# An adaLN block pair on eight cores: the convolution row spread behind the centring, a given order for the first chunk, ScalarE tables loaded ahead of the waits, and new work orders

## The chip, the cores and the metric

One Trainium2 chip, all eight NeuronCores. Each core computes one of the eight sequences and shares nothing with the others. The metric is the device time of one launch in microseconds, taken at the slowest core. PE is TensorE's matmul stream and PEld its weight loads, DVE is VectorE, ACT is ScalarE, POOL is GpSimd, SP is SyncE, which here only issues DMAs.

## What is computed

Two transformer-like layers over x of shape (8, 1024, 128), every sub-block wrapped in a modulation that comes from a conditioning vector. Cut to what matters:

```
h = layernorm(x) * (1 + ca) + sa
# layer 0, "attention": a Mamba block
xs, z = split(h @ W_in.T)                 # 256 + 256 channels
u     = silu(depthwise_conv4(xs) + conv_b)
delta = softplus(proj(u) @ W_dt.T + b_dt);  B, C = 16 + 16 more columns of proj(u)
for t: state = state * exp(delta_t * A) + delta_t * B_t * u_t;  y_t = sum_n C_t[n] * state[n]
x = x + ga * layernorm((y + u * D) * silu(z) @ W_out.T + h)
# layer 0, feed-forward: 128 -> 512 gated (silu), two 512 x 512 layers (gelu), 512 -> 128
# layer 1, "attention": projection, layernorm, 32 gates, a block-of-16 recurrence, projection
# layer 1, feed-forward: top 2 of 8 experts, 128 -> 64 -> 128 each (gelu)
```

## The kernel before, in words

**Chunks, ticks, rests.** A core's 1024 tokens go through the Mamba part in three chunks of 256, 512 and 256 tokens (CHUNKS). The 16 states of a chunk are 16 ticks, 48 in all. For tick k, POOL makes delta*B*u into the state tile (L988, called dbu here), ACT makes exp(delta*A) into the PSUM bank da, one instruction per half of the channels (L800), DVE scans each half (L1104) and multiplies both halves by C (L1117, prod), PE spreads row C over the partitions (L606, c_all) and adds prod into y by transposing matmuls (L591). All that lies before the ticks of a chunk (centring in_centre, its root in_root, scaling in_scale, turning back in_spread, modulation in_mod, the convolution folded with the input projection conv_a and conv, u, z, dt, the softplus steps clip, soft, soft_ln and delta, then du and the B and C rows bc_*) is the table BEFORE; all that lies behind them is the table BEHIND, for four rests of 256 tokens: norms (turn, centre, square, root, scale, spread), the feed-forward (gate, gated, hidden1, hidden2, down), the second layer (gates, rec_in, rec, att_out) and the experts (logits, top, weights, exp_h, expert, combine).

**How the order is set.** Each entry of the two tables gives an engine, a step and one place for each chunk or rest. programs() (L177) sorts these places in with the ticks (a tick is three places wide), engine by engine, and each engine issues its list in order. So a step that waits holds up everything behind it on its engine. A place None leaves the step out. The tick of ACT makes da for the tick after the one that DVE scans (DA_AHEAD = 1); POOL runs three ahead.

**The start.** SP issues the loads (L508 to L514: constants, the first 256 tokens of x, W_in, the second weights, the rest of x, the rest of the modulation weights, the large weights); ACT issues the convolution row (4 KB), the vectors and the first two columns' modulation weights (L787 to L789). PE starts on filler matmuls, warm(WARM) with WARM = 6, which write a bank that nobody reads (L543). Then prepare_conv (L545) spreads the convolution row over the partitions by two matmuls of one row by 512 (L549), warm(2) follows, and the list: in_centre (L634), modulation of two columns (L536), warm(6), in_spread (L642), warm(6), dtx, the product of two weights (L557), and the four half convolutions of chunk 0 (L679). DVE in prepare_first multiplies the spread row by W_in into w_conv (L1052) before it does anything of chunk 0; the convolutions wait for w_conv and for h.

**The rest of the first chunk before.** PE goes on with z, bc, dt 0, outw (two more weight products), dt 1, modulation (ten columns), b_first twice (spreads of the first B rows, from which ACT fills b_sb, L873), and then in_centre of chunk 1. DVE does, ahead of its first scan, bc_rest, bc_cast, clip twice, outw (L1063 to L1066), delta twice, du and modulation (L1073 to L1090). ACT does both u, z, bc_f, bc_hi, a table load, soft, soft_ln twice, bc_mid, b_first, skip, b_first, and then da of tick 0. z of a chunk is a Silu.

**Tables.** Silu, Gelu, Exp/Tanh and Exp/Ln lie in four sets. The kernel names one by hand, at soft (L851); the others are put in by the compiler ahead of the activation that needs them.

Of the kernel before, what the change touches and what calls it, by code (L numbers as in the profile page):

```python
# [22 lines left out]
P = 128  # L23
# [13 lines left out]
TAPS = 4  # L37
# [21 lines left out]
def columns(parts):  # L59
# [24 lines left out]
WARM = 6  # L84
# [33 lines left out]
]  # L118
BEHIND = [
# [14 lines left out]
    ("S", ("gate", "all"), (74.8, 137.25, 122.714, None)), ("E", ("gated", 0), (76.25, 134.5, 123.5, 170)),  # L134
# [80 lines left out]
def softs(c, i):  # L215

    return ND + c if c else i + 1
# [1152 lines left out]
```

## Time and profile before

| | us |
|---|---|
| three runs: median (lowest, highest) | 282.08 (277.34, 282.9) |
| the profiled execution's own time | 276.01 |
| its span, slowest core (core 7) | 274.2 |
| spans of the other seven cores | 269.5 to 272.0 |
| PE busy | 235.5 (86%) |
| DVE busy | 186.7 (68%) |
| ACT busy | 175.7 (64%) |
| POOL busy | 116.5 (42%) |

Times in a row of the timeline are: start, duration (of all instructions merged into that row, from the first start to the last end), engine, line, operation, output<-input, shapes, count, and in brackets how long the engine sat idle before it and what released it. PE records of f32 matmuls come as two per matmul.

### The profile page before, as it was taken

The page shows a single profiled execution, that of the slowest core. Times are in us where ns is not written, and L with a number is a line of the kernel's source. Part 1 is how long each engine was busy: PE and PEld are TensorE (multiplying, and loading weights), DVE is VectorE, ACT ScalarE, POOL GpSimd, SP SyncE. Part 2 cuts the span into 40 slices and gives each one's busy share as a digit, 9 for nine tenths or more (in the row PEclk, how much of TensorE's full clock was granted, in tenths as well). Part 3 has the DMA queues.
Part 4 walks back from the last instruction along what each step waited for, and adds up shares of the span by engine and source line. Part 5 has one row for each costly group of instructions (what it writes and reads, how often), then busy time and mean ns, then how long its engine had stood idle before and what let it go on. Part 6 is the DMA issues. An engine that isn't in the chain of part 4 may idle for free.

```text
span 274.2 us, 4011 instructions; the slowest of 8 cores (269.5 to 274.2 us)
## 1 busy us (share of the span) xinstructions
PE 235.5 (86%) x1182; PEld 185.7 (68%) x1182; DVE 186.7 (68%) x377; ACT 175.7 (64%) x388; POOL 116.5 (42%) x144
## 2 busy tenths in 40 slices
PE   8999699995486568968887889999999999897795
PEld 5888485563355437857676668788888987665564
DVE  0216697669999989999989968763114168657643
ACT  2116755998897658998787798864466662663430
POOL 1100792958995899494547841010112321411100
PEclk9999559999589878999999999999999999858869
DMA  7993165117432431312011000000000000000001
GB/s 142 312 337 133 39 69 63 35 47 138 118 102 65 79 76 54 45 19 59 30 50 42 17 0 2 0 2 0 0 0 4 0 1 4 0 0 0 20 2 57
DMA packets 8327, 14.84 MB, mean 54 GB/s; under 512 B 1089, under 2 KB 5601, under 8 KB 8178
## 3 DMA queue, kind: packets, MB, share of 16 engines
q1 hardware_dynamic: 8016, 14.41, 22.4%
q10 hardware_dynamic: 290, 0.17, 0.3%
q8 instruction: 10, 0.16, 0.2%
q14 instruction: 11, 0.09, 0.1%
HBM read 13.99 MB, written 0.59 MB: 53 GB/s over the span
## 4 chain that ended last, share of the span: by engine, by line
PE 58%; DVE 20%; ACT 11%; issue 7%; POOL 3%; DVEq 0%; ACTq 0%; POOLq 0%
PE bank L626 17%; DVE state L1104 9%; PE bank L621 6%; PE da L626 5%; PE y L591 5%; PE bank L679 4%; DVE prod L1117 4%; PE da L543 3%; PE bank L634 3%; ACT da L800 3%; PE c_all L606 2%; ACT L924 2%; PE da L621 2%; ACT g L924 2%; PE y L549 1%
## 5 line engine op out<-in xcount | busy, mean ns | idle before, releaser
L988 POOL TENSOR_TENSOR state<-du,b_sb 128x512 f32<-128x512 f32 (+1 forms) x48 | 78.3, 1636 | 28.5 <-ACT b_sb L873 17.5
L1104 DVE TENSOR_TENSOR_SCAN state<-da,carry,state 128x512 f32<-128x512 f32 (+1 forms) x64 | 62.2, 1002 | 2.6 <-ACT da L800 2.3
L800 ACT ACTIVATE da<-delta,neg_a 128x256 f32<-128x256 f32 (+1 forms) x96 | 51.5, 545 | 18.9 <-DVE state L1104 17.9
L1117 DVE TENSOR_TENSOR prod<-state,c_all 128x512 f32<-128x512 f32 (+1 forms) x48 | 40.5, 844 | 5.9 <-DVE state L1104 2.8
L591 PE MATMUL y<-C,prod 128*128 128x128 f32 x256 | 39.5, 291 | 0.0
L591 PEld LDWEIGHTS y<-C,prod 128*128 128x128 f32 x256 | 33.5, 152 | 5.0 <-issue 2.2
L606 PE MATMUL c_all<-bc,sel_c 96*128 96x256 bf16 (+1 forms) x48 | 16.0, 334 | 22.0 <-DVE prod L1117 20.8
L626 PE MATMUL bank<-g,W 128*128 128x256 f32 x112 | 28.1, 401 | 1.0 <-ACT g L924 0.7
L1016 POOL TENSOR_SCALAR var<-var 128x2 f32<-128x2 f32 x20 | 4.4, 220 | 53.7 <-ACT xn L806 53.7
L626 PE MATMUL bank<-h,W 128*128 128x256 f32 x112 | 26.4, 381 | 0.7 <-ACT h L924 0.7
L626 PEld LDWEIGHTS bank<-g,W 128*128 128x128 f32 x112 | 21.7, 200 | 4.5 <-ACT g L924 1.1
L606 PEld LDWEIGHTS c_all<-bc,sel_c 96*128 96x128 bf16 x48 | 4.8, 100 | 29.3 <-issue 28.9
L1104 DVE TENSOR_TENSOR_SCAN state<-da,state 128x256 f32<-128x256 f32 x32 | 20.7, 676 | 5.1 <-ACT da L800 5.1
L621 PE MATMUL bank<-hc,W 128*128 128x256 f32 x76 | 23.4, 422 | 0.7 <-DVE h L1207 0.5
L626 PEld LDWEIGHTS bank<-h,W 128*128 128x128 f32 x112 | 20.5, 190 | 4.1 <-ACT h L924 1.0
L806 ACT ACTIVATE xn<-bank 128x128 f32<-128x128 f32 x36 | 9.5, 272 | 13.5 <-PE bank L634 13.5
L621 PEld LDWEIGHTS bank<-hc,W 128*128 128x128 f32 x76 | 14.8, 215 | 3.9 <-DVE h L1207 1.2
L1123 DVE TENSOR_TENSOR xc<-bank,rstd 128x256 f32<-128x256 f32 x14 | 5.9, 420 | 13.8 <-POOL rstd L1018 13.8
L679 PE MATMUL bank<-h,w_conv 128*128 128x256 f32 (+1 forms) x48 | 15.2, 450 | 0.0
L1018 POOL TENSOR_TENSOR rstd<-var,minus_half 128x2 f32<-128x2 f32 x20 | 14.3, 716 | 1.7
L1023 POOL TENSOR_TENSOR h<-h 128x256 f32<-128x256 f32 x4 | 3.4, 850 | 26.8 <-DVE h L1232 26.8
L930 ACT ACTIVATE g<-bank,V 128x256 f32<-128x256 f32 x26 | 11.6, 466 | 3.1 <-PE bank L621 2.4
(228 smaller groups left out, 429.5 us busy)
## 6 DMA issues: line engine op xcount, KB each, us to landing
b_sb<-b_rows SPq DMA_DIRECT2D x16, 256.0 KB, 4.4
b_sb<-b_rows SPq DMA_DIRECT2D x28, 128.0 KB, 3.7
W<-in_w SPq DMA_DIRECT2D x1, 3524.0 KB, 20.3
W<-in_w SPq DMA_DIRECT2D x1, 736.0 KB, 7.5
h<-in_wmod SPq DMA_DIRECT2D x1, 640.0 KB, 10.6
out<-x_in SPq DMA_DIRECT2D x4, 128.0 KB, 1.7
x_in<-in_x SPq DMA_DIRECT2D x1, 384.0 KB, 9.1
W<-in_w SPq DMA_DIRECT2D x1, 256.0 KB, 5.6
```

Of the source, the lines that this page charges most:

```text
L591: last = nc.tensor.matmul(y_of(c, j, d), prod[:, k % PRODS, d, j * P:(j + 1) * P], ident, start=False, is_transpose=True, stop=(n == NS - ...
L606: nc.tensor.matmul(c_all[:, 0:T], sel_c[:, n:n + 1].to_broadcast([SPLIT * 2 * NS, P]), bc3[:, t0:t0 + T], start=True, stop=True).then_inc( ...
L621: filled(nc.tensor.matmul(take(pe, name)[0:m, 0:T], lhs, rhs, start=True, stop=True), name)
L626: last = nc.tensor.matmul(o[0:m, 0:T], lhs, rhs, start=(k == 0), stop=(k == len(pairs) - 1))
L679: last = nc.tensor.matmul(o[:, 0:T], w_conv[:, k, i * P:(i + 1) * P], h_at(t0, T, TAPS - 1 - k), start=(k == 0), stop=(k == TAPS - 1))
L800: nc.scalar.activation(da[d][:, 0:T], delta[:, d, t0:t0 + T], ACT.Exp, scale=neg_a[:, d * NS + n:d * NS + n + 1]).then_inc(s["da"], 1)
L924: nc.scalar.activation(own(dst, r), own(dst, r), func).then_inc(sr[done], NM)
L930: nc.scalar.activation(own(dst, r)[:, i], o[:, 0:T], ACT.Identity if batched(r, kind) else func, scale=v(scale, i) if scale else 1.0).then ...
L988: nc.gpsimd.tensor_tensor(state[:, k % RING, :, 0:T], du[:, :, t0:t0 + T], b_sb[:, k % SPREADS, None, 0:T].to_broadcast([P, ND, T]), ALU.m ...
L1018: nc.gpsimd.tensor_tensor(rstd[:, tiles], var[:, tiles], minus_half[:, tiles], ALU.pow).then_inc(sr["r_rstd"], 1)
L1104: nc.vector.tensor_tensor_scan(tile, da[d][:, 0:T], tile, carry[:, n, d:d + 1] if c else 0.0, ALU.mult, ALU.add).then_inc(s["state"], 1)
L1117: nc.vector.tensor_tensor(prod[:, k % PRODS, :, 0:T], state[:, k % RING, :, 0:T], c_all[:, None, 0:T].to_broadcast([P, ND, T]), ALU.mult). ...
```

## The change

It does five things. (1) prepare_conv moves on PE from ahead of in_centre to behind the first modulation, and on DVE from prepare_first to behind in_scale of chunk 0. The fillers warm(2) and twice warm(6) go, the first becomes warm(7). (2) The view conv_row is written another way over the same storage. (3) A function table() in ACT's program names every table load, and the call stands ahead of the waits of the activation. (4) The places of chunk 0 are given anew. On PE: in_centre, in_spread, dtx, the convolutions, dt 0, dt 1, bc, b_first 0, in_centre of chunk 1, modulation, b_first 1, c_all of tick 0, outw, in_spread of chunk 1, z of chunk 0, conv_a 0 of chunk 1, c_all of tick 1, then one half convolution of chunk 1 to each tick. On DVE: clip, delta and du come first; bc_cast, bc_lo, modulation, in_scale of chunk 1 and outw now stand among the scans of ticks 0 and 1. On ACT: soft stands right behind u, skip, b_first 1 and in_mod of chunk 1 behind da of tick 1; z of chunk 0 with both u of chunk 1 stands behind da of tick 5 (both u and z of chunk 1 stood behind da of tick 8). (5) All other places are new too: the convolutions, u and z of chunk 2 move from the ticks of chunk 0 into those of chunk 1; both z of chunk 1 stand together; on DVE, rec_in and scale 3 of rest 0 and the four gated of rest 1 move from ahead of the last tick to behind it; the combine steps of the rests come in the order 0, 1, 2, 3 (before 0, 2, 1, 3), all later against the rest's other steps.

```
-WARM = 6
+WARM = 7
...
 BEFORE (three places: chunk 0, 1, 2)
-    ("E", "in_centre", (-3.5, 1.929, 9.5)), ("S", "in_square", (-3.938, 1.5, 21.5)),
+    ("E", "in_centre", (1.067, 1.8, 24.5)), ("S", "in_square", (-8.667, -0.333, 26.5)),
...
-    ("S", ("u", 1), (-3.75, 23.5, 52.5)), ("E", ("z", 0), (1.357, 20.5, 51.333)),
-    ("S", ("z", 0), (-3.688, 23.75, 53.5)), ("E", ("z", 1), (None, 34.333, None)),
+    ("S", ("u", 1), (-3.8, 14.75, 62.667)), ("E", ("z", 0), (4.6, 28.5, 76.333)),
+    ("S", ("z", 0), (14.25, 53.333, 76.5)), ("E", ("z", 1), (None, 37.5, None)),
...
-        conv_row = prod[0:1, 0].rearrange("p a b -> p (a b)")[:, 0:ND * TAPS * P]
+        conv_row = prod[0:1].rearrange("p k a b -> p (k a b)")[:, 0:ND * TAPS * P]
...
                 warm(WARM)
-                prepare_conv()
-                warm(2)
                 pe.wait_ge(ld["consts"], 16)
...
                         modulation(modp, 0, 2).then_inc(s["mod"], 1)
-                    if (phase, c, st) in (("before", 0, "in_centre"), ("before", 0, "in_spread")):
-                        warm(WARM)
+                        prepare_conv()
...
+                resident = [""]
+
+                def table(name, also=()):
+
+                    if resident[0] != name and resident[0] not in also:
+                        nc.scalar.preload_act_table_set(name)
+                        resident[0] = name
+
+                def table_of(func):
+
+                    if func == ACT.Exp:
+                        table("exp_and_others", ("natural_log_exp_and_others",))
+                    elif func == ACT.Tanh:
+                        table("exp_and_others", ("silu_and_others", "gelu_and_others"))
+                    elif func == ACT.Silu:
+                        table("silu_and_others")
+                    elif func == ACT.Gelu:
+                        table("gelu_and_others")
...
                         k, d = g + DA_AHEAD, third
+                        table_of(ACT.Exp)
                         act.wait_ge(s["neg_a"], 1)
...
                     elif kind == "u":
+                        table_of(ACT.Silu)
                         o = full(act, (c, ("conv", i)))
...
                     elif kind == "soft":
 
-                        if c or i == 0:
-                            nc.scalar.preload_act_table_set("natural_log_exp_and_others")
+                        table("natural_log_exp_and_others")
...
                 def prepare_first():
...
-                    prepare_conv(0)
-                    prepare_conv(1)
                     dve.wait_ge(s["mod"], 1)
...
                     {"tick": tick, "before": before, "behind": behind}[phase](c, st)
+                    if (phase, c, st) == ("before", 0, "in_scale"):
+                        prepare_conv(0)
+                        prepare_conv(1)
```

The same call of table_of stands ahead of z, gate, hidden1, hidden2, exp_h, gates, top and the conditioning vector's Silu; soft_ln calls table.

## Rows read from the trace of the kernel before

**Rows 1.** Stretches: length, busy PE, PEld, DVE, ACT, POOL, granted clock, DMA share, GB/s.
```profile
31.00:47.00 16.00, 13.28 (x56) 9.37 (x56) 14.68 (x25) 9.50 (x30) 10.91 (x13) 0.72 0.54 63
47.00:68.00 21.00, 18.05 (x86) 11.49 (x84) 15.76 (x26) 19.65 (x35) 15.97 (x20) 0.98 0.34 72
68.00:100.00 32.00, 20.42 (x114) 14.83 (x112) 30.65 (x30) 25.25 (x46) 26.90 (x24) 0.80 0.38 88
...
186.00:222.00 36.00, 36.00 (x196) 32.21 (x195) 8.72 (x29) 19.80 (x56) 6.52 (x14) 1.00 0.00 1
222.00:254.00 32.00, 28.50 (x122) 21.50 (x120) 22.52 (x84) 15.66 (x48) 6.37 (x11) 0.84 0.00 1
```
**Rows 2.** Timeline of core 7, start to first convolution: one DMA issue, then PE.
```profile
0.98 2.93 PE L543 MATMUL da<-ones 128*128 128x128 f32 x12 [0.98 <-POOL ones L957]
...
1.63 0.45 ACTq L789 DMA_DIRECT2D h<-in_wmod  x1
...
3.84 3.78 PE L549 MATMUL y<-prod,ones 1*128 1x512 f32 x4
...
8.56 1.06 PE L634 MATMUL bank<-C,x_in 128*128 128x128 f32 x4
9.42 0.85 PE L536 MATMUL da<-cond,h 128*128 128x1 f32 x4
10.13 2.78 PE L543 MATMUL da<-ones 128*128 128x128 f32 x12
12.75 0.38 PE L642 MATMUL bank<-C,xc 128*128 128x128 f32 x2
...
14.30 1.89 PE L557 MATMUL c_all<-W 128*128 128x256 f32 x8
16.03 3.62 PE L679 MATMUL bank<-h,w_conv 128*128 128x256 f32 x16
```
**Rows 3.** DMA issues: size and us from issue to landing of the first modulation weights.
```profile
h<-in_wmod ACTq DMA_DIRECT2D x1, 128.0 KB, 5.8
```
**Rows 4.** Timeline of PE on core 0.
```profile
8.60 0.98 PE L536 MATMUL da<-cond,h 128*128 128x1 f32 x4 [1.68 <-DMA h<-in_wmod]
```
**Rows 5.** Timeline, 22 to 31 us: a table load, DVE's work ahead of its first scan.
```profile
22.19 1.28 ACT L851 ACT_TABLE_LOAD   x1
23.48 0.23 ACT L853 ACTIVATE neg_a<-V 128x32 f32<-128x32 f32 x1
24.61 0.41 DVE L1063 COPY w_outc<-y 128x256 f32<-128x256 f32 x1
...
25.15 0.40 DVE L1066 CAST sel_g<-C 24x512 bf16<-24x512 f32 x1
...
26.98 0.16 DVE L1073 TENSOR_SCALAR bank<-bank 128x4 f32<-128x4 f32 x1
...
28.23 0.15 DVE L1090 TENSOR_SCALAR vec<-bank 128x1 f32<-128x1 f32 x1
...
30.95 0.69 DVE L1104 TENSOR_TENSOR_SCAN state<-da,state 128x256 f32<-128x256 f32 x1 [2.56 <-ACT da L800]
```
**Rows 6.** Timeline, 29 to 46 us: PE at either level, a tick with a half convolution.
```profile
29.74 2.08 PE L634 MATMUL bank<-C,x_in 128*128 128x128 f32 x8
...
44.40 1.88 PE L679 MATMUL bank<-h,w_conv 128*128 128x512 f32 x4
44.66 0.69 DVE L1117 TENSOR_TENSOR prod<-state,c_all 128x512 f32<-128x512 f32 x1 [0.40 <-DVE state L1104]
```
**Rows 7.** Groups of ACT's instructions by line and shape: da, table loads.
```profile
L800 ACT ACTIVATE da<-delta,neg_a 128x256 f32<-128x256 f32 x64 | 29.7, 474 | 11.5 <-DVE state L1104 10.6
L800 ACT ACT_TABLE_LOAD x9 | 11.5, 1283 | 1.0 <-DVE state L1104 0.9
```
**Rows 8.** Timeline, 62 to 73 us: POOL and DVE at the change to chunk 1.
```profile
62.69 2.36 POOL L1004 TENSOR_TENSOR delta<-delta,skip 128x1024 f32<-128x1024 f32 x1 [3.15 <-ACT skip L859]
...
70.61 2.46 DVE L1104 TENSOR_TENSOR_SCAN state<-da,carry,state 128x512 f32<-128x512 f32 x2
```

More of the change, by code:

```diff
@@ L93 @@
 BEFORE = [
[24 rows of a table removed]
[24 rows of a table added]
 ]
 BEHIND = [
[14 rows of a table removed]
-    ("S", ("gate", "all"), (74.8, 137.25, 122.714, None)), ("E", ("gated", 0), (76.25, 134.5, 123.5, 170)),
[33 rows of a table removed]
-    ("S", ("exp_h", 3), (212, 229, 221, 236)), ("S", ("exp_h", "all"), (213, 230, 222, None)),
[5 rows of a table removed]
[14 rows of a table added]
+    ("S", ("gate", "all"), (77.8, 149.5, 120.5, None)), ("E", ("gated", 0), (79.25, 146.25, 121.5, 181)),
[33 rows of a table added]
+    ("S", ("exp_h", 3), (211, 225, 221, 237)), ("S", ("exp_h", "all"), (213, 226, 231, None)),
[5 rows of a table added]
 ]
@@ L836, in before @@
                     elif kind == "z":
+                        table_of(ACT.Silu)
                         o = full(act, (c, st))
@@ L857, in before @@
                     elif kind == "soft_ln":
+                        table("natural_log_exp_and_others")
                         act.wait_ge(s["exp_dt"], softs(c, i))
@@ L922, in behind @@
                             if batched(r, kind):
+                                table_of(func)
                                 act.wait_ge(sr["pre"], of(r, "pre", pres(r, kind) + NM))
@@ L925, in behind @@
                         else:
+                            if not batched(r, kind):
+                                table_of(func)
                             o = full(act, (r, st))
@@ L933, in behind @@
                     elif kind == "gates":
+                        table_of(ACT.Tanh)
                         if r == 0:
@@ L941, in behind @@
                     elif kind == "top":
+                        table_of(ACT.Tanh)
                         act.wait_ge(sr["gap"], of(r, "gap", 1))
@@ L947, in behind @@
                         nc.scalar.activation(own(g_sb, r), o[0:SPLIT * EXPERTS, 0:T], ACT.Copy).then_inc(sr["gs"], 1)
+                table_of(ACT.Silu)
                 act.wait_ge(ld["vecs"], 16)
```

146 rows, old and new, of tables (BEFORE, BEHIND) are left out of this document.

## The prediction

> **What bounds the kernel now.** I read the stretches first. From 31 to about 154 us the scan sets the pace: in the stretch from 68 to 100 DVE is busy 30.65 of 32 us while PE is busy 20.42 [rows 1]. In the first chunk that is looser. From 31 to 47 nobody is full (DVE 14.68 of 16, PE 13.28, at a mean granted clock of 0.72), and from 47 to 68 ACT is the fullest, 19.65 of 21, with PE at 18.05 and DVE at 15.76 [rows 1]. From 186 to 222 PE is busy all of 36 us and DVE only 8.72: the feed-forwards of the rests, a pure PE bound. From 222 to 254 PE still has 28.50 of 32, at a granted clock of 0.84 [rows 1]. Then the timelines: a start of 31 us in which no scan runs (its beginning stands in [rows 2]). So three things can move the end: the time at which the scans of the first chunk run, what holds them up later, and how much of PE's work is left once the scans are through. Time gained early is kept, since behind it comes DVE-bound and then PE-bound work; time gained on ACT or POOL alone is not.
>
> **The start: convolution row and fillers.** On core 7 the fillers run from 0.98 to 3.91, 12 records, 0.24 us each, the row's matmuls from 3.84 to 7.6, in_centre from 8.56 and the first modulation from 9.42; in_spread then stands at 12.75 [rows 2]. With the row behind, PE has warm(7), 14 records by 0.24 = 3.4 us, to 4.4, then in_centre to about 5.5. The modulation can't follow: its weights are issued at 1.63 and land 5.8 us later, at 7.4 [rows 2, 3]; on core 0 PE sat idle 1.68 us for them and started only at 8.60 [rows 4]. So: modulation 7.5 to 8.35, the row's matmuls 3.78 us at the pace of [rows 2], to 12.1. in_centre's root and scaling lie beside that (in_centre's end to in_spread was 12.75 - 9.62 = 3.1 us before, with 5.5 + 3.1 = 8.6 now) and are hidden. in_spread thus stands at 12.1 in place of 12.75. Hiding the row gains 0.65 us and no more, since the wait for the modulation weights was underneath it. On DVE the two multiplications into w_conv end less than 1 us behind the row and are covered by dtx.
>
> Behind in_spread the second warm(6) goes: dtx started at 14.30 and can start at 12.5, 1.8 us earlier [rows 2]. Here I chose, since it depends on the level of PE's clock. The filler and centring records run at 0.21 to 0.24 us per 128 columns up to 12.75, and from 14.30 dtx's eight records of 256 columns take 1.73 us from start to start: 0.216 for twice the columns. That is the step from 1.2 to 2.4 GHz, and ahead of it lay fillers, in_centre, the modulation and fillers again from 7.6 on; the row's matmuls and the fillers ahead of them had not brought it. In the new order PE idles from 5.5 to 7.4 and then has only single columns and the row until 12.1. I take it that PE is at 1.2 GHz then and runs about as long at it as it did from 7.6 to 12. in_spread, dtx and 16 convolution records are 0.2 + 1.73 + 3.46 = 5.4 us at 2.4 GHz [rows 2]. From 12.1, with 4.3 us at half pace (costs 2.15 us): 12.1 + 5.4 + 2.15 = 19.65. The convolutions ended at 19.65 before [rows 2]. **Term 1: 0**, bounds -2.5 (2.4 GHz from in_spread on) and +3.2 (1.2 GHz through all of it: 12.1 + 10.8 = 22.9). I take the middle since the level rose at some time within the work before too.
>
> The Trainium skill ("TensorE: Matmul & The Clock Gate", Part 1) says that the gated half rate is the default and that sustained activity releases it. By that rule the fillers were doing a job, and taking 14 out speaks against the change. The trace agrees so far as it goes: only after a stretch of full matmuls did the records shorten.
>
> **From the convolutions to the fourth tick.** dt comes first now, soft's table load stands right behind u and lies beside dt (1.28 us that was in line at 22.19 [rows 5]), z (1.0 us on PE, 0.6 on ACT) is gone from here, and on DVE outw and modulation no longer stand ahead of du and the first scan. Counting through the engines' lists I get du done at 25.9, b_first at 25.9, dbu 0 at 27.3 and the first scan at 27.4, against 30.95 [rows 5]: 3.5 us earlier. But the 2.56 us that DVE waited there were its slack, and what it did before now stands among the first scans: outw from 24.61 to 25.55, modulation's 12 instructions from 26.98 to 28.38 [rows 5], bc_cast 0.3, together 2.6 us. in_scale of chunk 1 also waits for a square that ACT makes only after bc_mid, and bc_lo now holds scan 1 of tick 0 for 1.3. By the same count the scan of tick 3 starts at about 37 as before, 37.2. **Term 2: -0.3**, bounds -2.6 (all of the moved work fits in waits) and +1.5.
>
> **The rest of the first chunk.** A tick with a half convolution of 512 tokens costs PE 1.72 for it (1.88 with the last one's drain) plus 0.43 and 0.11 for prod and C: 2.27 us, and DVE waits 0.40 in it [rows 6]. Four such ticks stand now in ticks 1 to 4, where they stood in 4 to 8. At 29.74 in_centre's records take 0.25, so PE is at 1.2 GHz there; the mean clock of 0.72 up to 47 says that it stays low half of that time [rows 1, 6]. I count one and a half of the halves at 3.4 in place of 1.72, which holds the early scans up by 2.5 us. Against that u of chunk 1 comes about 2.3 us earlier, and it is ACT that paces what follows. ACT then has three ticks of da more behind the block (3 x 0.95 [rows 7]) and in_square 2 (0.8), less z (0.6): nothing won, nothing lost. The change to chunk 1 needs soft_ln, then POOL's delta from 62.69 and du and dbu behind it, some 7 us, to the scan at 70.61 [rows 8]; soft and soft_ln hold their places against the ticks. **Term 3: -0.5**, bounds -2.5 and +5.
>
> **Table loads.** A load takes 1283 ns wherever it stands [rows 7]. The nine ahead of da sat behind idle time of 1.0 us in all, so at most that much wait can be shared with a load by calling it earlier [rows 7]. From the lists, 25 loads become 24, since the Exp/Ln set now serves the da behind soft_ln. z of chunk 2 shares a set with gate; z of chunk 0 needs none of its own, as it stands with u of chunk 1. While ACT loads, a da stands behind, but at 3.6 us a tick DVE mostly doesn't see it. **Term 4: -0.5**, bounds 0 and -2.
>
> The Trainium skill ("ScalarE: Activation LUTs", What ACT_TABLE_LOAD costs) adds 1.38 us of drain to 1.28 of load, 2.66 per switch; by that the load saved would be worth that much of ACT's time. The trace disagrees: the activation behind the load at 22.19 starts at 23.48, 1.29 later [rows 5].
>
> **The PE-bound end.** I summed the records that stand in PE's list behind tick 40, about where PE becomes the bound, at 0.108 us per 128 columns [rows 2]: 89.0 us before, 88.3 now, and DVE has one scaling less ahead of it (0.4). What moved beyond the last tick (four gated of rest 1, rec_in) goes where DVE has 27 of 36 us free [rows 1]. **Term 5: -1.1**, bounds -3 and +3, from the 3.5 us that PE idles between 222 and 254 and the clock of 0.84 there [rows 1]: all combines stand later, which leaves more to put into the waits of rest 3's recurrence, but fewer steps lie right behind its gates.
>
> **Sum.** 0 - 0.3 - 0.5 - 0.5 - 1.1 = -2.4 us. The profiled execution took 276.01 (span 274.2), so 273.6 on its own scale. The median of the three runs is 282.08, 6.1 above it; the difference taken off it gives 279.7, and that is the forecast. A set of runs like the profiled one would lie near 273.6, and the range has to hold that too. A measurement of this kernel tells about 2%, 5.6 us, from no change; by my sum the change is not seen.
>
> **The rivals.**
> *A, PE warm early.* warm(7) and in_centre make an unbroken 4.4 us against 2.9, so PE may rise to 2.4 GHz at about 4 to 5 us and keep it over the row. Then the row takes 1.9, in_spread stands at 10.3, and the convolutions end by 15.9: -3.7. With the halves of chunk 1 at full pace as well, another -2.5. Against it: the idle 1.9 us behind in_centre, and on core 0 a modulation record run of 0.98 us behind such a pause, no faster than core 7's 0.85 [rows 2, 4]. Sum with terms 4 and 5: 282.1 - 7.8 = 274.3.
> *B, the slower one: the low clock under the convolutions of chunk 1.* They are issued in order in front of c_all of ticks 1 to 4, so each half at 1.2 GHz holds its tick at 3.4 + 0.85 + 0.2 = 4.5 us against DVE's 1.8. It decides if all four run low, that is if PE's waits between them for in_mod and prod keep the clock down past tick 4: 4 x (4.5 - 2.27) = 8.9 us later, of which about 2.3 is the head start of u. Then ACT's block starts 6.6 later and the whole loop with it. With terms 2 and 5: 282.1 + 6.6 - 1.4 = 287.3. For it speaks the 0.72 [rows 1]; against it that the same matmuls, once they came back to back, ran at 2.4 GHz at 44.40 [rows 6].
> *C, the end is better filled.* The 3.5 us of idle and the lost clock between 222 and 254 both go, some 3.5 + 0.16 x 32 = 8.6 at most, half of it 4.3: 282.1 - 1.3 - 4.3 = 276.5, just at the edge.
> *D, the tables do nothing.* If the compiler's loads already stood ahead of the last wait, term 4 is 0: 280.2. Inside the likeliest case.
>
> **How the numbers follow.** My sum with D 0.50 (its own range 276 to 283), A 0.18, B 0.15, C 0.17. Faster by over 2% is A and half of C, 0.26 with a little of the first; slower by over 2% is B less its weaker half and some of the first case's upper end, 0.18. The range reaches from 271 (A, or my sum on the profiled execution's scale) to 287 (B).
>
> **What would show it.** In the new profile: in_spread at about 12 us on core 7 with the modulation just behind 7.4; dtx's eight records lasting over 3 us (right) or 1.9 (rival A); the convolutions' end at 19 to 20.5; the first scan near 27.5 and that of tick 3 near 37; the first scan of chunk 1 at 68 to 71; 24 table loads of 1.28; PE busy through 186 to 220. A scan of chunk 1 behind 73 would be B, one before 67 would break terms 1 to 3; a gain behind 186 of over 3 us breaks term 5.

## The result, and the profile after

| | before | after |
|---|---|---|
| runs on the same chip: median us (lowest to highest, number) | 277.37 (273.66 to 288.49, 20) | 274.41 (273.28 to 275.5, 20) |
| ratio after to before, 95% interval | | 0.9937 [0.9912, 0.9962] |
| the profiled execution's own time | 276.01 | 274.68 |
| span of the slowest core | 274.2 | 272.9 (core 6) |
| mean of the eight spans | 270.9 | 270.6 |

The kernel is 0.6% faster by the ratio: the interval lies below 1, but the gain is well inside the 2% that a measurement tells from no change. The forecast was 279.7 us, with a gain of 2.4. The three runs shown with it had a median of 282.08, and twenty have 277.37: the forecast's base was 4.7 us too high. In some executions of every kernel here the cores of one die show a lower granted clock and run longer; the ratios leave these out, and e5 below, whose profile fell in such an execution, has none.

The stretches of the slowest core after (columns as in [rows 1], which are of core 7):

```profile
31.00:47.00 16.00, 16.00 (x58) 10.73 (x59) 11.87 (x32) 8.44 (x24) 10.87 (x13) 0.72 0.47 59
47.00:68.00 21.00, 16.40 (x74) 9.88 (x73) 16.92 (x29) 19.00 (x37) 14.07 (x18) 0.92 0.46 80
68.00:100.00 32.00, 22.86 (x134) 18.51 (x132) 31.41 (x34) 26.10 (x44) 25.31 (x21) 0.84 0.27 76
186.00:222.00 36.00, 35.70 (x186) 30.43 (x185) 11.88 (x30) 20.92 (x61) 8.36 (x17) 1.00 0.00 1
222.00:254.00 32.00, 27.54 (x143) 21.79 (x141) 22.12 (x91) 18.41 (x55) 7.13 (x12) 1.00 0.00 1
```

Two rows differ in kind from [rows 1]. From 31 to 47 PE is busy all 16 us (before 13.28), and DVE, which should be scanning, has 11.87 (before 14.68): a new PE bound sits in the first ticks. From 222 to 254 PE works less (27.54 against 28.50) at a granted clock of 1.00 against 0.84.

To put places on it I took, on every core of each profiled execution, the time of the first scan of some ticks (96 scans of the state, two to a tick); the table has the mean of the eight cores, in us. "Low" is how much of the last segment had a granted clock of one half. The ratios are of the slowest core, over all runs of a kernel, and e1 to e14 are the experiments of the next section.

| kernel | start to tick 3 | 3 to 16 | 16 to 40 | 40 to 47 | 47 to end (low) | mean span | ratio to before |
|---|---|---|---|---|---|---|---|
| before | 36.7 | 33.4 | 83.7 | 23.6 | 93.5 (9.5) | 270.9 | 1 |
| after | 40.2 | 30.5 | 84.9 | 20.9 | 94.1 (3.4) | 270.6 | 0.9937 |
| e1 tables | 36.5 | 33.5 | 82.2 | 23.5 | 90.2 (2.1) | 266.0 | 0.9823 |
| e2 start | 37.1 | 33.3 | 83.8 | 23.6 | 92.6 (7.0) | 270.5 | 1.0088 |
| e3 orders | 39.6 | 30.5 | 84.9 | 20.9 | 94.1 (3.4) | 270.1 | 0.9933 |
| e4 row first | 37.7 | 30.5 | 84.8 | 20.9 | 94.1 (3.4) | 268.0 | 0.9896 |
| e6 old orders, row | 35.4 | 33.3 | 82.0 | 23.5 | 91.6 (5.4) | 265.8 | 0.9773 |
| e7 b_first | 40.6 | 30.5 | 85.5 | 20.9 | 94.1 (3.9) | 271.7 | 1.0001 |
| e8 mixed orders | 38.4 | 30.5 | 93.7 | 23.5 | 91.1 (4.7) | 277.2 | 1.0259 |
| e9 filled end | 37.2 | 33.5 | 83.6 | 23.6 | 90.8 (3.1) | 268.7 | 0.9855 |
| e10 e4, filled end | 38.1 | 30.5 | 84.8 | 20.9 | 93.1 (0) | 267.3 | 0.9831 |
| e11 loads behind | 36.7 | 33.4 | 82.6 | 23.6 | 91.6 (4.8) | 267.9 | 0.9843 |
| e12 30 loads | 38.3 | 36.2 | 85.0 | 23.5 | 91.7 (5.3) | 274.7 | 1.0175 |
| e13 C first | 37.0 | 34.8 | 85.4 | 20.9 | 93.1 (0) | 271.1 | 0.9969 |
| e14 e6, filled end | 35.7 | 33.2 | 81.9 | 23.5 | 91.1 (3.6) | 265.3 | 0.9750 |

The first two lines hold the whole result: +3.5 to tick 3, -2.9 to tick 16, +1.2, -2.7, +0.6. Two gains and three losses cancel in the mean span, which moves by 0.3 us. The slowest core moves by more, 274.2 to 272.9: in before it is core 7, with 17.1 us of low clock in its end, and in after every core has 3.4 there.

**The start.** The slowest core after, timeline of PE:

```profile
8.81 0.98 PE L536 MATMUL da<-cond,h 128*128 128x1 f32 x4 [2.66 <-DMA h<-in_wmod]
9.73 3.77 PE L549 MATMUL y<-prod,ones 1*128 1x512 f32 x4
13.43 0.69 PE L642 MATMUL bank<-C,xc 128*128 128x128 f32 x2
13.91 3.62 PE L557 MATMUL c_all<-W 128*128 128x256 f32 x8
17.33 4.68 PE L679 MATMUL bank<-h,w_conv 128*128 128x256 f32 x16
```

Against [rows 2], dtx takes 3.62 us in place of 1.89, so PE was at 1.2 GHz through it and into the convolutions (4.68 against 3.62). On this core the modulation could start at 8.81, when its weights had landed (6.81 to 9.05 by core, mean 8.05), and the row, now in line behind them, moved everything by it. The convolutions of chunk 0 end at 20.2 (mean; 18.2 to 22.0 by core), before at 19.7.

**The first ticks.** The same core and view, PE first and then DVE:

```profile
34.09 0.39 PE L606 MATMUL c_all<-bc,sel_c 96*128 96x256 bf16 x1
34.28 1.06 PE L566 MATMUL y<-C,W 128*128 128x128 f32 x4
35.13 0.63 PE L569 MATMUL y<-C,W 128*128 128x128 f32 x2
35.56 1.06 PE L642 MATMUL bank<-C,xc 128*128 128x128 f32 x4
36.41 1.91 PE L687 MATMUL bank<-W,h 128*128 128x256 f32 x4
38.12 2.79 PE L679 MATMUL bank<-h,w_conv 128*128 128x512 f32 x4
40.75 0.27 PE L606 MATMUL c_all<-bc,sel_c 96*128 96x256 bf16 x1
...
29.24 0.69 DVE L1127 TENSOR_TENSOR_SCAN state<-da,state 128x256 f32<-128x256 f32 x1 [0.69 <-POOL state L1013]
...
41.54 0.69 DVE L1140 TENSOR_TENSOR prod<-state,c_all 128x512 f32<-128x512 f32 x1 [2.36 <-PE c_all L606]
42.14 1.26 DVE L1127 TENSOR_TENSOR_SCAN state<-da,state 128x256 f32<-128x256 f32 x2
```

The first scan starts at 29.24 (mean 27.4, before 30.3). Then C of tick 1, the second L606, stands on PE behind outw, in_spread, z and the first half convolution of chunk 1: from 34.28 to 40.75, mostly at 1.2 GHz (2.79 for the convolution, 1.88 in [rows 6]). DVE waits 2.36 us for it with the product of tick 1 and does the scan of tick 3 only behind that. On core 7 of after the convolution runs at full pace, and DVE still waits:

```profile
35.11 1.88 PE L679 MATMUL bank<-h,w_conv 128*128 128x512 f32 x4
36.83 0.27 PE L606 MATMUL c_all<-bc,sel_c 96*128 96x256 bf16 x1
...
37.61 0.69 DVE L1140 TENSOR_TENSOR prod<-state,c_all 128x512 f32<-128x512 f32 x1 [1.34 <-PE c_all L606]
```

Its tick 3 comes 20.0 us behind the end of its convolutions 0, core 6's 20.1, so the low clock of this one convolution does not set the delay alone. The early scans are given back within three ticks, and then some: ticks 0 to 2 take 12.7 us in the mean, before 6.5.

### The profile page after: what moved, and what is told of

Read it like the earlier page. It is cut to its first block, busy times and chain, and to the rows that moved or that the text cites. A ratio compares the mean times of both kernels' runs of the same rounds, so it can differ in the third digit from the quotient of the medians.

```text
span 272.9 us, 3959 instructions; the slowest of 8 cores (268.0 to 272.9 us)
## 1 busy us (share of the span) xinstructions
PE 233.7 (86%) x1156; PEld 182.7 (67%) x1156; DVE 187.1 (69%) x377; ACT 173.7 (64%) x387; POOL 117.7 (43%) x144
## 4 chain that ended last, share of the span: by engine, by line
PE 52%; DVE 16%; ACT 13%; issue 8%; POOL 6%; DMA 3%; ACTq 1%; DVEq 0%; POOLq 0%
PE bank L626 16%; DVE state L1127 6%; PE bank L621 4%; DVE prod L1140 4%; PE da L626 4%; PE y L591 3%; PE bank L679 3%; ACT da L817 3%; ACT L789 3%; POOL state L1013 3%; PE bank L634 3%; DMA h<-in_wmod 3%; PE c_all L626 3%; PE c_all L606 2%; PE bank L687 2%
## 5 line engine op out<-in xcount | busy, mean ns | idle before, releaser
L591 PE MATMUL y<-C,prod 128*128 128x128 f32 x256 | 40.1, 295 | 0.0
L606 PE MATMUL c_all<-bc,sel_c 96*128 96x256 bf16 (+1 forms) x48 | 15.9, 331 | 20.5 <-DVE prod L1140 20.5
L626 PE MATMUL bank<-g,W 128*128 128x256 f32 x128 | 30.0, 382 | 1.1 <-ACT g L944 0.7
L626 PEld LDWEIGHTS bank<-g,W 128*128 128x128 f32 x128 | 23.7, 190 | 5.3 <-ACT g L944 1.3
L606 PEld LDWEIGHTS c_all<-bc,sel_c 96*128 96x128 bf16 x48 | 4.7, 99 | 29.1 <-issue 28.6
L626 PEld LDWEIGHTS bank<-h,W 128*128 128x128 f32 x112 | 21.2, 195 | 2.9 <-ACT h L944 0.2
L621 PE MATMUL bank<-hc,W 128*128 128x256 f32 x66 | 19.3, 401 | 1.4 <-DVE h L1230 1.4
L679 PE MATMUL bank<-h,w_conv 128*128 128x256 f32 (+1 forms) x48 | 17.3, 498 | 0.0
L823 ACT ACTIVATE xn<-bank 128x128 f32<-128x128 f32 x30 | 8.0, 272 | 11.5 <-PE bank L634 11.4
L621 PEld LDWEIGHTS bank<-hc,W 128*128 128x128 f32 x66 | 11.5, 198 | 4.1 <-DVE h L1230 2.2
```

The source lines that it names most:

```text
L591: last = nc.tensor.matmul(y_of(c, j, d), prod[:, k % PRODS, d, j * P:(j + 1) * P], ident, start=False, is_transpose=True, stop=(n == NS - ...
L606: nc.tensor.matmul(c_all[:, 0:T], sel_c[:, n:n + 1].to_broadcast([SPLIT * 2 * NS, P]), bc3[:, t0:t0 + T], start=True, stop=True).then_inc( ...
L621: filled(nc.tensor.matmul(take(pe, name)[0:m, 0:T], lhs, rhs, start=True, stop=True), name)
L626: last = nc.tensor.matmul(o[0:m, 0:T], lhs, rhs, start=(k == 0), stop=(k == len(pairs) - 1))
L679: last = nc.tensor.matmul(o[:, 0:T], w_conv[:, k, i * P:(i + 1) * P], h_at(t0, T, TAPS - 1 - k), start=(k == 0), stop=(k == TAPS - 1))
```

## The experiments

**e1, e2, e3: one part of the change each, on the kernel before.**

```
e1  + table(), table_of() and their calls ahead of the waits, the conv_row view; nothing else
e2  + warm(7), no other fillers; prepare_conv behind modulation (PE), behind in_scale (DVE)
e3  + the new BEFORE and BEHIND; nothing else
```

> The kernel before, with only the table loads named by hand ahead of the waits (old start, old orders). Theory 1, the loads are not on the path: 24 loads in place of 25, each still 1.28 us, and a ratio to before between 0.997 and 1.003. Rival, the loads carry the measured gain: ratio near 0.994, and DVE's idle time ahead of its scans (released by da) falls by over 1 us.

> The kernel before, with only its start changed: warm(7), the row's matmuls behind the first modulation, no other fillers, the multiplications into w_conv behind in_scale. Theory 1, the row now waits under the modulation weights' DMA and PE runs dtx and the first convolutions at 1.2 GHz: the convolutions of chunk 0 end 0.3 to 1 us later than before in the mean of the cores, spread by over 2 us between cores, and the whole comes out at 1.000 to 1.006. Rival, the shorter start carries the gain: convolutions end earlier, ratio near 0.994.

> The kernel before, with only the two tables of places replaced (old start with its fillers, automatic table loads). Theory 1, the orders carry all of the gain and the new start costs some of it back: ratio 0.988 to 0.994, convolutions of chunk 0 end at 19 to 20.3 us on all cores, first scan near 27. Rival, the orders give nothing by themselves: ratio 0.998 to 1.002.

e1: 270.79 us against 276.0, ratio 0.9823 [0.9766, 0.9881]. e2: 277.69, 1.0088 [1.0051, 1.0125]. e3: 274.32, 0.9933 [0.9892, 0.9973]. The orders alone give the whole change. The start alone costs. In the mean of its profile this hardly shows (its segments up to tick 47 differ from before's by 0.4 us at most, and the end is shorter), but on its slowest core it does: core 4, with a span of 276.5, has the latest convolutions (21.5) and 17.1 us of low clock in its end. The tables alone, which my theory had at nothing, give nearly three times what the change gives. On top of the new orders they give nothing: from tick 3 on the segments of e3 and after agree within 0.1 us, and the 0.6 between them at tick 3 is the start's. So the question was why the tables are worth 1.8% in the old orders and nothing there. The groups of ACT's table loads by line, first e3, then e1, each on one core:

```profile
L800 ACT ACT_TABLE_LOAD x8 | 10.3, 1283 | 0.3 <-DVE state L1104 0.2
L924 ACT ACT_TABLE_LOAD x6 | 7.7, 1283 | 0.3
L851 ACT ACT_TABLE_LOAD x3 | 3.8, 1283 | 0.1
L839 ACT ACT_TABLE_LOAD x3 | 3.8, 1283 | 0.1
L930 ACT ACT_TABLE_LOAD x2 | 2.6, 1283 | 0.0
L950 ACT ACT_TABLE_LOAD x1 | 1.3, 1283 | 2.1 <-issue 2.1
L834 ACT ACT_TABLE_LOAD x1 | 1.3, 1283 | 0.0
```

```profile
L792 ACT ACT_TABLE_LOAD x24 | 30.8, 1283 | 2.5 <-issue 2.1
```

Both have 24 loads, and so has after. The new orders had already taken out the twenty-fifth, with the loads left to the compiler; table() found nothing more to save there. In the old orders it did. ACT of core 4, kernel before and then e1:

```profile
114.76 1.28 ACT L859 ACT_TABLE_LOAD   x1
116.06 0.63 ACT L859 ACTIVATE skip<-skip 128x512 f32<-128x512 f32 x1
...
117.06 1.28 ACT L800 ACT_TABLE_LOAD   x1
118.36 0.69 ACT L800 ACTIVATE da<-delta,neg_a 128x512 f32<-128x512 f32 x1
```

```profile
115.03 1.28 ACT L792 ACT_TABLE_LOAD   x1
116.33 0.63 ACT L881 ACTIVATE skip<-skip 128x512 f32<-128x512 f32 x1
...
117.22 0.68 ACT L820 ACTIVATE da<-delta,neg_a 128x512 f32<-128x512 f32 x1
```

da comes 1.14 us sooner in this place, though the load ahead of skip stands 0.27 later, and the tick there takes 3.48 us in place of 4.22. From tick 16 to 40 e1 is 1.4 us shorter than before; the rest of it lies in other ticks.

**e5, e11, e12: the place of the loads, or their number?** e5 and e11 are one kernel: e1, with each load moved behind the waits of its activation; e5 has no ratio, and e11 is its repeat. e12 keeps the loads ahead, but loads the Exp set anew though the Exp/Ln set, which has Exp too, is there.

```
e5, e11                                       e12
-  table_of(ACT.Exp)                          -  table("exp_and_others", ("natural_log_exp_and_others",))
   act.wait_ge(...)                           +  table("exp_and_others")
+  table_of(ACT.Exp)
```

> The kernel before with the 24 hand-named table loads of e1, but each placed behind the waits of its activation (soft's first stands where it stood). Theory 1, the gain of e1 comes from sharing waits with loads: the stretch from the scan of tick 16 to that of tick 40 goes back from 82.2 to about 83.3 us, the ratio to before lies at 0.994 to 1.000. Rival, it comes from the one load fewer and from what follows of it: the stretch stays near 82.5 and the ratio at 0.980 to 0.988.

> The same kernel as e5, whose one profile was of a run in which the cores of one die were disturbed: the 24 loads of e1, each behind the waits of its activation and not ahead of them. Theory 1 (most of what the tables give is the 25th load, 1.28 us in the chain of the scans at 117 us, and with it where the clock's low stretches fall): 0.985 to 0.992. Theory 2 (the loads' place ahead of the waits is what gives it): 0.998 to 1.002.

> The kernel of e1 with the loads ahead of the waits, but with the table of exponentials loaded anew although the one for the logarithm (which has the exponential too) is there, so with 25 loads or more. Theory 1 of e11 (the load less counts): the 1.28 us at 117 us come back, and the scan of tick 40 follows that of tick 16 after 83.0 to 83.7 us (82.2 in e1), time 0.990 to 1.000. Theory 2 (the place counts): like e1, 82.2 us and 0.982.

e11: 271.66, ratio 0.9843 [0.9788, 0.9899], which can't be told from e1. e12: 281.09, ratio 1.0175 [1.0105, 1.0246]. ACT's table loads in e11, then in e12:

```profile
L792 ACT ACT_TABLE_LOAD x24 | 30.8, 1283 | 6.0 <-issue 2.1 <-PE bank L621 1.6 <-PE bank L626 1.0
```

```profile
L792 ACT ACT_TABLE_LOAD x30 | 38.5, 1283 | 2.6 <-issue 2.1
```

In e11 the loads sit behind 6.0 us of ACT's idle time, in e1 behind 2.5, and it hardly matters: 0.4 us from tick 16 to 40. (e11's end is 1.4 us longer than e1's, with 2.7 more of it low.) e12 has six loads more than e1 (the table goes to and fro between da and the softplus steps), and its tick 47 comes at 183.0, e1's at 175.8: 7.2 us for 7.7 us of loads. The delay falls where the loads are: 1.8 us to tick 3 with one load more ahead of the first scan, 2.7 from 3 to 16 with three, 2.7 from 16 to 40 with two. Neither theory had counted on six. The number counts, nearly at full price in this part of the kernel; the place counts for little. The Trainium skill ("ScalarE: Activation LUTs", What ACT_TABLE_LOAD costs) puts 2.66 us on each switch, drain included; six of them would be 16.0, and the run shows 7.2.

**e4, e6, e7: the row ahead of the wait, in either order.**

```
e4 (after), e6 (e1 with e2's start)           e7 (e4)
+  prepare_conv()                             -  E b_first 1: 1.933    +  E b_first 1: 1.75
   pe.wait_ge(s["cond"], 1)                   -  S b_first 1: 2.5      +  S b_first 1: -3.05
   pe.wait_ge(ld["wmod0"], 16)
   modulation(modp, 0, 2).then_inc(...)
-  prepare_conv()
```

> The changed kernel, with the row's matmuls on PE between in_centre and the wait for the first modulation weights. Theory 1, on a core the start is set by the landing of these weights and then 3.8 us of row: with the row under that wait, the convolutions of chunk 0 end at 17.5 to 19 us on all cores (18.2 to 22.0 in the changed kernel), and the whole is 1.5 to 3 us shorter than the changed kernel, ratio to before 0.983 to 0.989. Rival, the scans of the first chunk are held by PE's low clock in ticks 1 to 5 and not by the start: the convolutions end earlier but the scan of tick 5 stays near 44, ratio near 0.993.

> e1 (old orders, tables named ahead of the waits) with warm(7), no other fillers, and the row's matmuls between in_centre and the wait for the first modulation weights, as in e4. Theory 1, start and orders add up: convolutions of chunk 0 end near 17.8 us in the mean of the cores (19.5 in e1), scan of tick 16 near 68.3, and if the end stays as in e1 the ratio to before is 0.972 to 0.979. Rival, what is won early only moves PE's low stretches: the scan of tick 16 is early, but the stretch from tick 47 to the end grows from 90.2 to over 92, ratio 0.982 or above.

> e4 (changed kernel, row first) with the second b_first ahead of the ten modulation columns on PE and right behind bc_hi on ACT. Theory 1, the second b_first behind the modulation's 3.5 us and behind skip on ACT is what held POOL's third product and so the scans of ticks 2 and 3: the scan of tick 3 goes from 37.7 to 34 to 36 us, ratio to before 0.980 to 0.987. Rival, the order of PE behind it (in_spread, z and half a convolution at 1.2 GHz ahead of C of tick 1) holds the ticks: tick 3 moves by less than 1 us, ratio 0.988 to 0.992.

e4: 272.38, ratio 0.9896 [0.9852, 0.994]; its convolutions end at 17.8 where after's end at 20.2, and its tick 3 comes 2.5 earlier. The row now fills the wait for the weights. The ratio is just above the range that I expected (0.983 to 0.989). e6: 270.35, 0.9773 [0.9717, 0.9829]; beside e1 its tick 3 is 1.2 earlier. e7 went the wrong way: 275.2, 1.0001 [0.9976, 1.0025]; its tick 3 is 2.9 later than e4's, and 0.9 of that is there when its convolutions end. In its trace the first half convolution of chunk 1 ran at 1.2 GHz or nearly so on six cores (3.3 to 3.6 us). PE on core 4 of e7:

```profile
37.06 3.55 PE L679 MATMUL bank<-h,w_conv 128*128 128x512 f32 x4
40.45 0.27 PE L606 MATMUL c_all<-bc,sel_c 96*128 96x256 bf16 x1
```

b_first was not what held tick 3: POOL could begin its third product at 31.04 (core 6 of e4: 33.05), and C of tick 1 still came at 40.45, with DVE 2.63 us idle for it.

**e13: C ahead of chunk 1's work** (e10, below, with two places changed).

```
-  E z 0: 4.6,  E conv_a 0 of chunk 1: 4.8    +  5.1 and 5.2   (C of tick 1 stands at 5)
```

> The kernel of e10 with two places of TensorE's list changed: z of chunk 0 and the first convolution of chunk 1 stand behind the product of C for tick 1 (slots 5.1 and 5.2), not ahead of it (4.6 and 4.8). Theory 1 (tick 3 was 3.0 us late in after because the matmul of C for tick 1 stood behind these two at 1.2 GHz, 1.9 and 2.8 us of them, and the product on VectorE waited 2.36 us for it): scan of tick 3 from 38.1 us to 36.0 to 37.0, tick 16 up to 1 us earlier, time 0.979 to 0.983. Theory 2 (the wait moves to the second half of b_first, which ScalarE copies at 32 to 34 us): tick 3 stays at 38, time 0.983.

PE on core 1 of e13, and last DVE's product of tick 2:

```profile
36.00 0.37 PE L612 MATMUL c_all<-bc,sel_c 96*128 96x256 bf16 x1 [1.18 <-DVE prod L1147]
36.16 1.92 PE L693 MATMUL bank<-W,h 128*128 128x256 f32 x4
37.87 2.91 PE L685 MATMUL bank<-h,w_conv 128*128 128x512 f32 x4
...
41.49 1.88 PE L685 MATMUL bank<-h,w_conv 128*128 128x512 f32 x4
43.21 0.28 PE L612 MATMUL c_all<-bc,sel_c 96*128 96x256 bf16 x1
...
43.59 0.69 DVE L1147 TENSOR_TENSOR prod<-state,c_all 128x512 f32<-128x512 f32 x1 [4.46 <-PE c_all L612]
```

C of tick 1 is out before them, at 36.00, and tick 3 comes 1.1 us sooner in the mean (37.0), though the convolutions 0 of this profile end 0.8 later than e10's. Tick 2 itself goes from e10's 3.7 us to 1.8: the wait for C of tick 1 is shown to cost the 1.9 between them. Ticks 0 and 1 stay as long as in after (5.6 and 3.5, before 2.2 and 1.8). And C of tick 2 now stands behind two half convolutions, so that tick 3 takes 6.6 us in place of 2.3, and tick 5 comes at 45.8 in place of 42.7. The time I expected was missed: the ratio went to 0.9969 [0.9938, 1.0], from e10's 0.9831. The wait was moved and grew.

**e8: the new order of the first steps with the old one of the rests** (e4, with before's BEHIND).

> e4 (changed kernel, row first) with the old table of what lies behind the ticks. Theory 1, the loss of the new orders against e1 in the ticks of chunks 1 and 2 (84.8 us from tick 16 to tick 40 in place of 82.2) lies in the new places behind the ticks: this stretch takes 82 to 83.5, and the ratio to before is 0.975 to 0.984. Rival, it lies in chunk 2's convolutions, u and z, which now share chunk 1 with the feed-forward of rest 0: the stretch stays at 84.5 or more.

282.89, ratio 1.0259 [1.0197, 1.032]. Tick 3 to 16 is as in after, 30.5; then one tick, 25 to 26, takes 14.4 us on every core, where e4's longest (26 to 27) takes 6.9. So the run can't tell its two theories apart; it shows that one of the new tables doesn't work with the other's old form.

**e9, e10, e14: fillers in the end.** By the table, e1 gained 3.3 us behind tick 47, where PE has the same records as before. The stretch from tick 47 to the end, one line each of: before, core 6; e1, core 6; e1, core 5:

```profile
178.30:272.00 93.70, 85.34 (x423) 69.80 (x421) 47.74 (x173) 46.26 (x130) 14.60 (x28) 0.95 0.02 7
```

```profile
176.70:266.20 89.50, 80.33 (x423) 66.22 (x421) 47.64 (x173) 45.80 (x130) 14.55 (x28) 1.00 0.02 7
```

```profile
172.20:266.80 94.60, 86.47 (x423) 70.66 (x421) 47.77 (x173) 46.20 (x130) 14.54 (x28) 0.93 0.02 7
```

The same 423 records take PE 80.33 us at 1.00, 85.34 at 0.95 and 86.47 at 0.93, and the stretch follows: 89.5, 93.7, 94.6. In before a row of the stretches at the low level reads 256.00:262.80 on core 6, PE 6.37 of 6.80 busy, granted clock 0.50. What PE did just ahead is a number of short waits, here on core 0 of before:

```profile
241.18 0.44 PE L642 MATMUL c_all<-C,xc 128*128 128x128 f32 x2 [1.11 <-DVE xc L1123]
...
245.75 1.99 PE L626 MATMUL da<-g,W 128*128 128x256 f32 x8 [0.74 <-DVE g L1305]
...
248.74 0.70 PE L621 MATMUL da<-h,W 128*128 128x256 f32 x2 [0.99 <-DVE h L1255]
...
253.17 0.66 PE L642 MATMUL bank<-C,xc 128*128 128x128 f32 x2 [1.27 <-DVE xc L1123]
```

```
+  for _ in range(n): nc.tensor.matmul(y[0][:, 0:P], ones[:], ones[:], start=True, stop=True)
e9 (before), e14 (e6):  n = 4, 3, 4, 5 ahead of spread 3 of rest 3, combine of rest 0,
                        att_out and spread 4 of rest 3
e10 (e4):               n = 6, 2, 2 ahead of att_out, centre 4 and weights of rest 3
```

> The kernel before, with 16 filler matmuls (128x128, into a bank that nothing uses any more) in the four waits of TensorE that the trace of before shows between 240 and 253 us (1.11, 0.74, 0.99 and 1.27 us idle). Nothing else is changed, so no step is earlier by its order. Theory 1 (what separates the tails of the kernels is mostly the stretches at the low clock between 233 and 262 us: 9.4 us of them in before and 93.5 us from the scan of tick 47 to the end, 0.4 us of them and 89.5 us on seven cores of the kernel with only the table loads changed): the low stretches there go, tail at 89.5 to 91 us, time 0.985 to 0.992 of before. Theory 2 (the tail is set by its chain of steps and the low stretches fall beside it): tail stays at 93 to 94 us, time 1.00; if the fillers only stand in the way, up to 1.005.

> The kernel after with the row matmuls ahead of the modulation's wait (0.9896 of before), and 10 fillers in the wait for h ahead of the last att_out (1.72 us idle), the one ahead of the last centre 4 (0.58) and the one ahead of the last weights (0.50). Theory 1: the low stretch of 3.4 us at 250 to 254 us goes, the tail goes from 94.1 to about 92.4 us (by the kernels with the old orders, whose tail is 91.5 us with 3.4 us of it and 89.5 with 0.4), time 0.982 to 0.986. Theory 2: tail stays at 94.1, time 0.99.

> The kernel of e6 (orders of before, 24 table loads ahead of their waits, row matmuls behind the fillers and ahead of the modulation) with the 16 fillers of e9 in the end. Theory 1 (the low stretches of the end go): tail from 91.6 to 89.6 to 90.5 us, time 0.970 to 0.977. Theory 2 (e6 had its good share of undisturbed ends already): tail 91.6, time 0.977.

e9: 272.06 against 276.23, ratio 0.9855 [0.9794, 0.9917], with no step of the kernel changed. Its core 1, with the fillers among the 455 records, and then e10's core 0:

```profile
177.30:266.90 89.60, 84.36 (x455) 70.24 (x453) 47.68 (x173) 46.12 (x130) 14.56 (x28) 1.00 0.02 7
```

```profile
174.70:267.70 93.00, 86.19 (x450) 70.39 (x449) 49.92 (x177) 48.57 (x138) 16.42 (x30) 1.00 0.02 7
```

Not every core of e9 is spared (0 to 7.4 us low), but the mean end is 2.7 shorter. e10: 271.21, 0.9831 [0.9774, 0.9888], its end 93.1 in place of 94.1, with nothing low on any core; the interval overlaps e4's, so the gain in time is not shown. e14: 268.75, 0.975 [0.9708, 0.9792], the fastest of all, though from e6 it can't be told, and its ends are only 0.5 shorter.

## Why the prediction was off

**Base.** The gain was forecast at 2.4 us; the medians differ by 2.96 and the ratio says 1.75. The forecast of 279.7 is 5.3 above the 274.41 measured, and the step that failed most is the last of the sum, "the median of the three runs" as the base: 282.08, where twenty runs have 277.37, 4.7 too high. The profiled execution, 276.01, was the better base, and the text knew that a set of runs near it would lie at 273.6 (it lies at 274.4). That the total gain came near is luck. Measured by the segments that its terms stand for, the mean span moves by 0.5 + 3.0 - 2.9 + 1.2 - 2.1 = -0.3 us and not by -2.4; most of the measured gain is the slowest core's, and no term was about that.

**Term 1** (end of the convolutions 0): measured +0.5, inside the bounds. The step that missed a little is the start of the modulation behind its weights, put at 7.5 and measured at 8.05 in the mean, 9.05 at the latest. The lower bound, too, was mis-summed: 12.1 + 5.4 is 17.5, 2.15 ahead of 19.65 and not 2.5. That PE would run at 1.2 GHz through dtx was right (3.62 us), and with it rival A falls.

**Term 2** (-0.3, bounds -2.6 and +1.5): **wrong, +3.0** (tick 3 moved from 36.7 to 40.2 in the mean, 0.5 of it being term 1's; the text had it at about 37). The first scan came as counted, 27.4. What failed is the step behind it: I counted what DVE does among the first scans and not what PE does between C of tick 0 and C of tick 1. Those rows were priced, but one part on, in term 3. By e13 the wait for C is worth 1.9 us; e7 speaks against b_first. The other 1.1 or so lies in ticks 0 and 1, and its cause stays open.

**Term 3** (-0.5): measured -2.9, beyond the bound by 0.4. The -0.5 did not follow from its own figures either: 2.5 of delay less 2.3 of head start is +0.2. Tick 16 stands at 70.7, as forecast (68 to 71), so terms 1 to 3 together gave +0.6 where the text had -0.8. Most of terms 2 and 3 is one thing, cut in two: the ticks that held the half convolutions later are free of them now. This is rival B in its weak form: the halves stand in front of C, as it said, but only the first ran low, and not on every core (1.88 to 2.79 us; the next have 1.88), and the price was about 3 us and not 8.9.

**Term 4** (-0.5, 25 loads to 24): **wrong for this kernel**, where the tables add nothing to the new orders (e3 0.9933, after 0.9937), and too small in the old ones, where the load less (1.4 us from tick 16 to 40) and an end with less low clock, at which nothing in the edit aimed, gave 1.8%. The count of 24 was right, its cause was not: the new orders alone have 24, with the loads left to the compiler. From tick 16 to 40 the change cost 1.2 us in place of a gain, and e3 has that loss too, so it is the orders'. By the first scans of the ticks it lies at the start of chunk 2: from tick 32 to 40 after takes 22.7 us, before 20.2, while from 16 to 32 it is 1.2 shorter. Which step makes it I did not settle. Rival D was right about the time of this term, by another reason than its own.

**Term 5** (-1.1): measured -2.1 from tick 40 to the end, inside the bounds, but for another reason. At a granted clock of 1.00, the old orders take 23.5 + 89.5 = 113.0 us there (e1's best cores), the new ones 113.9 (e10, whose fillers are in it). By these two the orders cost 0.9 us there, and the other 3.0 of the gain came with 6.1 us less at the low clock (9.5 to 3.4). That was the clock's half of rival C; PE's idle time between 222 and 254 stayed (4.46 us of 32 on core 6, before 3.50 on core 7). The rows of [rows 1] are of core 7, which had 17.1 us of low clock in its end, where the others had 4 to 10: the clock of 0.84, read from the slowest core, was that core's alone (0.94 to 1.00 on the others).

## What to carry to other kernels

When steps move, count each engine's queue between two operands that one instruction of the bound engine needs: here PE's, between C of one tick and the next. Before a part is costed, see whether another part of the change has its gain already (the loads: 25 before, 24 with the orders alone). And try small independent work, or fillers, where the matrix engine waits several times in a row ahead of a stretch at the low clock: here 16 fillers in four waits of 0.7 to 1.3 us gave 1.5%, the new orders 0.7%.

## What the runs showed of the hardware

With the same PE records, the time from tick 47 to the end varies from core to core by its low stretches: 89.5 us with none or 0.4 us of them (e1), and in before 91.7 with 4.0, 92.5 with 6.8, 93.7 with 10.2, 96.7 with 17.1. That is about 0.4 us for each us at the low level. In before and in e1 it sets which core is the slowest (17.1 us of low clock on core 7, 13.6 on core 5); in after, where each core has 3.4, the start sets it.

At the start the granted clock does not show the level: in the stretch from 8.90 to 19.20 of after's core 6 it reads 1.00, while dtx's eight records take 3.62 us there and 1.89 in [rows 2]. The trace's records of the granted clock begin on that core at 19.5 us (on others between 4.3 and 17.3), so the 1.00 is no reading. Ahead of the first record only the durations of the matmuls tell.

```profile
8.90:19.20 10.30, 10.30 (x23) 6.66 (x24) 2.63 (x6) 0.56 (x1) 0.00 (x0) 1.00 1.06 332
```
